# Crossing from attention to the MLP: order of weight loads, roundings and one bias addition

### What does this kernel compute?

```python
ln_out = layernorm(x, ln2_s, ln2_b)
q = ln_out @ w_q + b_q
k, v = jnp.split(encoder_states @ w_kv + b_kv, 2, axis=-1)
ctx = merge_heads(attention(split_heads(q), split_heads(k), split_heads(v), cross_mask))
x = x + ctx @ w_co + b_co
ln_out = layernorm(x, ln3_s, ln3_b)
mlp_out = gelu(ln_out @ w1 + b1) @ w2 + b2      # w1: 512 x 2048, w2: 2048 x 512
return x + mlp_out
```

### What was edited?

The requests of w1's chunks 0 to 2 move on GpSimd's queue from ahead of the wait for the last placed rows to behind it, where chunk 3's already was. ScalarE rounds the four chunks in pairs 4 to 7 of the last step instead of 2 to 5, and VectorE subtracts them in pairs 4 to 7 instead of 3 to 6. VectorE's subtraction of the first MLP input moves from pair 2 to pair 3. In the first MLP batch GpSimd adds b2 to the residual at m = 5 instead of m = 2.

```diff
@@ attention, gpsimd
         pool.wait_ge(v_summed, NT * G)
-        mlp.load_w(nc.gpsimd, 0)
-        mlp.load_w(nc.gpsimd, 1)
-        mlp.load_w(nc.gpsimd, 2)
+
         pool.wait_ge(stacked[0], stacked_by(G - 1))
         pool.wait_ge(stacked[1], stacked_by(G - 1))
-        mlp.load_w(nc.gpsimd, 3)
+        for c in range(4):
+            mlp.load_w(nc.gpsimd, c)
         mlp.round_y(pool, 0, 0)
         round_cx(G - 2)
         bias_res(G - 1)
@@ attention, scalar
                 if last and u == 1:
                     mlp.scale_y(act, 0)
-                if last and 2 <= u < 6:
-                    mlp.round_w(act, u - 2)
+                if last and u >= 4:
+                    mlp.round_w(act, u - 4)
@@ attention, vector
-                if last and u == 2:
+                if last and u == 3:
                     mlp.split_y(dve, 0, 0)
-                if last and 3 <= u < 7:
-                    mlp.split_w(dve, u - 3)
+                if last and u >= 4:
+                    mlp.split_w(dve, u - 4)
@@ mlp_section, gpsimd
             for m in range(M):
                 if not (first and m == 0):
                     round_g(pool, b, m)
-                if m == 2:
+                if m == (5 if first else 2):
                     pool.wait_ge(res_loaded, DMA * b + DMA)
                     if first:
                         pool.wait_ge(b2_loaded, DMA)
```

### Where does the old version spend its time?

How to read it: one execution, slowest core, us unless ns; L and a number is a source line. 1 busy time by engine, 2 the same in 40 slices (tenths; PEclk the granted TensorE clock), 3 DMA queues, 4 the chain that set the end, 5 groups by cost and what they waited for, 6 DMA issues and landing times. The chain is left out here.

```text
span 1843.7 us, 32773 instructions
## 1 busy us (share of the span) xinstructions
PE 1613.2 (87%) x11072; PEld 1116.5 (61%) x11072; DVE 1162.8 (63%) x2301; ACT 967.7 (52%) x2062; POOL 323.1 (18%) x337
## 2 busy tenths in 40 slices
PE   5899899977898899788999999957999899989993
PEld 4777777766777777567888888933333333323320
DVE  5777777786888888573222222337677778868752
ACT  3666666665766666562111111103566666656674
POOL 4011111111111111122222222210102212203112
PEclk9899999988999999879999999977999999999996
DMA  6334444454544444622101002262465556546511
GB/s 208 69 97 104 102 104 102 116 147 109 143 118 117 120 120 109 167 96 86 35 35 35 34 34 66 75 138 71 112 166 140 134 148 158 133 128 166 120 57 60
DMA packets 139696, 197.29 MB, mean 107 GB/s; under 512 B 20432, under 2 KB 72280, under 8 KB 139576
## 3 DMA queue, kind: packets, MB, share of 16 engines
q1 hardware_dynamic: 134136, 180.79, 37.8%
q0 software_dynamic: 3104, 10.49, 1.9%
q10 hardware_dynamic: 2336, 4.46, 0.8%
HBM read 93.75 MB, written 42.73 MB: 74 GB/s over the span
## 5 line engine op out<-in xcount | busy, mean ns | idle before, releaser
L2168 DVE TENSOR_REDUCE style_mx<-style_ps_a 128x2 f32<-128x1024 f32 x256 | 309.1, 1222 | 55.2 <-PE style_ps_a L2397 53.2
L2010 ACT ACTIVATE style_probs<-style_ps_s 128x1024 f32<-128x1024 f32 x256 | 261.6, 1022 | 136.2 <-PE style_ps_s L2421 121.2
L455 ACT ACTIVATE attn_sc<-attn_sc,attn_neg_max 128x256 f32<-128x256 f32 x512 | 254.5, 503 | 83.6 <-DVE attn_neg_max L613 82.2
L1180 DVE TENSOR_TENSOR mlp_g_lo<-mlp_g,mlp_g_hi 128x512 fp32r<-128x512 f32 x64 | 51.8, 809 | 273.6 <-POOL mlp_g_hi L1068 273.6
L613 DVE CUSTOM_DVE_ANT_0 attn_sc<-attn_sc,attn_mask_add 128x256 f32<-128x256 f32 x512 | 207.8, 461 | 18.4 <-DVE attn_sc L602 0.2
L1129 ACT ACTIVATE mlp_g<-mlp_ps_h,mlp_b_col 128x256 f32<-128x256 f32 x128 | 53.8, 472 | 299.1 <-PE mlp_ps_h L1246 299.1
L465 ACT ACTIVATE attn_probs_t<-attn_ps_t 128x1024 f32<-128x1024 f32 x128 | 131.1, 1024 | 141.8 <-PE attn_ps_t L826 141.6
L2421 PEld LDWEIGHTS style_ps_s<-style_q_stack,style_k_stack 51*128 51x128 f32 x512 | 49.0, 187 | 238.6 <-ACT style_probs L2010 208.5
L826 PE MATMUL attn_ps_t<-attn_ident,attn_sc 128*128 128x128 f32 x1024 | 140.1, 282 | 28.5 <-ACT attn_probs_t L465 28.5
L2421 PE MATMUL style_ps_s<-style_q_stack,style_k_stack 51*128 51x512 f32 x512 | 131.1, 508 | 37.6 <-ACT style_probs L2010 24.8
L602 DVE TENSOR_TENSOR attn_sc<-attn_ps_s,attn_mask_mul 128x1024 f32<-128x1024 f32 x128 | 155.7, 1217 | 0.5 <-PE attn_ps_s L814 0.4
(11 more groups left out here) (212 smaller groups left out, 3468.9 us busy)
## 6 DMA issues: line engine op xcount, KB each, us to landing
attn_q_stack<-attn_qk_hi SPq DMA_DIRECT2D x256, 64.0 KB, 2.1
attn_k_stack<-attn_qk_hi SPq DMA_DIRECT2D x240, 64.0 KB, 2.0
style_qk_rows<-style_qk_hi SPq DMA_DIRECT2D x28, 512.0 KB, 2.8
style_q_stack<-style_qk_rows SPq DMA_DIRECT2D x32, 384.0 KB, 6.8
style_k_stack<-style_qk_rows SPq DMA_DIRECT2D x32, 384.0 KB, 9.1
attn_q_stack<-attn_qk_lo SPq DMA_DIRECT2D x128, 64.0 KB, 2.0
x<-attn_x_res SPq DMA_DIRECT2D x16, 512.0 KB, 3.0
attn_k_stack<-attn_qk_lo SPq DMA_DIRECT2D x120, 64.0 KB, 2.0
```

Of the source, the lines that this page charges most:

```text
L455: nc.scalar.activation(sc[:, u % NS, h, t, :], sc[:, u % NS, h, t, :], ACT.Exp, bias=neg_max[:, u % NS, h, t:t + 1], scale=-1.0, accum_out ...
L2010: nc.scalar.activation(probs[:, hg % 2, 2 * m:2 * m + 2, i, :], ps_s[:, :, :], ACT.Exp, scale=SCALE).then_inc(exped, 1)
L2168: nc.vector.tensor_reduce(mx[:, 2 * (m % 2) + i, m // 2 % 4::4], ps_a[:, half_of(b, key), :, :], axis=AX.X, op=ALU.max).then_inc(turn_read, 1)
```

### What were the times without the change?

| what | value |
|---|---|
| median of three | 1842.96 us |
| the profiled execution's own time | 1845.48 us |
| its span in the profile | 1843.7 us |
| busy share: TensorE, VectorE, ScalarE, GpSimd | 87%, 63%, 52%, 18% |
| TensorE busy and granted clock, 698 to 756 us | 52.08 of 58.00 us, 1.00 |
| the same, 770 to 785 us | 2.24 of 15.00 us, 0.63 |
| the same, 785 to 800 us | 14.56 of 15.00 us, 0.69 |
| the same, 845 to 860 us | 5.83 of 15.00 us, 0.77 |
| k rows placed (64 KB), median from issue to landing | 2.0 us |
| rounding and subtraction of the first MLP input (`round_y`, `split_y`) | 1.06 and 1.23 us |
| statistics of the next MLP batch done | 844.2 us |
| its reciprocal deviation, two GpSimd instructions | 850.38 to 853.80 us |

### What was predicted before the run?

The prediction took two GpSimd waits, for the placed rows and the first residual's bias, to hold up the other engines between attention and MLP. Gains of 1.5, 6 and 1.5 us sum to 9 us: 1834 us, range 1827 to 1842.

### Did it help?

The kernel needs nearly the same time, 0.48% less.

The kernel after takes 1836.66 us (median of 16 runs, 1833.02 to 1841.39) beside 1846.06 us of the kernel before (16 runs too): ratio 0.9952, 95% interval 0.9942 to 0.9963. That is 9.4 us less. The profiled span went from 1843.7 to 1835.1 us.

The account below looks back on a forecast made before the run.

Parts of the forecast that it names:

- The wait for the bias row: First MLP batch: with the bias at the sixth pair, deviation at 847.6, normalised rows at 850 instead of later, 6 us won.
- The clock behind the shorter gap: Behind TensorE's gap ahead of the turn of x: a shorter gap spares some half-speed matmuls, 1.5 us by estimate.
- The wait for the placed rows: Last attention step: rows without chunks beside them arrive at 775.5, pair 4's masking starts at 781 instead of 789.30, 8.3 us won.
- the 1.5 us that the prediction kept: Last attention step: what remains of 8.3 us after three steps with rounding and split in series take about 25 instead of 18.14.
- The price that it named for late chunks: Last attention step: four roundings each wait 4 us more for late chunks, 16 us lost against 9 won, 1850 us; slower 0.05.

### Why was the prediction right in its sum, and which steps failed?

**The main cause is the late bias.** In the kernel before, GpSimd waits at the first MLP batch's third pair for the bias row, 17.25 us, and adds it at 847.38; behind that wait stand the roundings of the next hidden tiles and the reciprocal deviation of the next batch, and TensorE idles 9.17 us until the next batch's x is normalised and it can turn (transpose) it. With this one line moved and nothing else, the kernel took 1838.34 us beside 1846.49 (ratio 0.9956, 0.9941 to 0.9972), and the idle time fell to 2.75 us. With the whole change but this line, it took 1844.34 (0.9994, 0.9981 to 1.0006). The whole change measured 0.9952.

**The wait for the bias row.** The prediction gave it 6 us: normalised rows at 850, the turn of x right behind. Between attention's last projection and the first MLP store, the kernel before takes 55.30 us and the one after 49.08: 6.2 us. The size was right in this pair; between the whole change and the change without this line it is 7.5 us (56.55 against 49.08). The reason was only half of it. The prediction named the deviation as what the bias holds up, and treated the hidden tile as ready for VectorE's subtraction. With the deviation alone put ahead of the bias, x was turned at 856.38 and the time stayed (0.9993, 0.9976 to 1.0009). The rounding of the hidden tile is held up as well, and VectorE takes it first. The Trainium skill, page "PSUM — Partial Sum Buffer", section "Engine vs sequencer instructions", says that the queues of ScalarE, VectorE and GpSimd are strict FIFO. The trace of that kernel agrees: the deviation was ready at 845.9, yet VectorE idled 6.66 us on a subtraction that stands earlier in its order, and normalised at 855.24.

**The clock behind the shorter gap.** The prediction added 1.5 us for half-speed matmuls that would be spared. Between the traces of before and after that term did not appear. Stretches of 4 us behind the gap, first of the kernel before, then of the kernel after (stretch, its length, TensorE busy, weight loads, VectorE, ScalarE, GpSimd, granted clock, DMA share, GB/s):

```profile
852.00:856.00 4.00, 0.00 (x0) 0.00 (x0) 2.79 (x4) 0.00 (x0) 2.40 (x2) 0.54 0.00 0
856.00:860.00 4.00, 3.81 (x21) 3.85 (x22) 0.04 (x1) 0.00 (x0) 0.00 (x0) 0.61 0.18 40
```

```profile
848.00:852.00 4.00, 3.67 (x23) 3.70 (x24) 0.18 (x1) 0.00 (x0) 0.00 (x0) 0.70 0.31 112
852.00:856.00 4.00, 4.00 (x22) 3.59 (x22) 0.57 (x1) 2.21 (x6) 1.23 (x2) 0.87 0.05 19
```

The first matmuls after the shorter gap still ran at full speed (the eight transposes took 1.06 us, 1.94 in the kernel before), but then the clock fell as well, to a mean of 0.70 and 0.87. TensorE's busy time multiplied by the missing share of the clock is 1.5 us before and 1.6 us after. The same sum over stretches of 1 us is 1.5 (before), 2.3 and 2.5 us in the three traces with the bias at m = 2, and 1.7 (after), 1.7 and 1.5 us in the three with it at m = 5. From these means about 0.5 us is spared, by estimate, not 1.5.

**The wait for the placed rows.** The prediction said that requesting the weight chunks behind the placed rows of q and k wins 8.3 us at pair 4 (the fifth of the eight pairs of heads in the last attention step), and that 6.8 are given back because a chunk's rounding on ScalarE and its subtraction on VectorE then fall into one pair. The direction held, both sizes missed. Without the chunks beside them the rows were seen at 777.20, 3.8 us behind the end of their issue and not 2.0, and the first MLP input's subtraction took 2.05 us instead of 1.23; pair 4's masking came at 783.34, 6.0 us earlier than at 789.30 before. Three pairs then took 24.49 us instead of 18.14, 6.4 given back, and pair 7's masking started at 807.83 against 807.44. So the 1.5 us that the prediction kept were not there at that point. The price that it named for late chunks, 4 us at each of four roundings, was not paid: no rounding in pairs 4 to 7 shows a wait for its chunk, and the first starts at 787.46, right behind the exponentials.

About 0.6 us came back behind it, by a way that the prediction did not name. Before (first two rows) GpSimd's addition to attention's residual runs beside the first of VectorE's four reductions that follow pair 7's masking; after (last two rows) it has run earlier.

```profile
807.55 2.36 POOL L332 TENSOR_TENSOR attn_x_res<-attn_x_res,attn_bo_row 128x1024 f32<-128x1024 f32 x1 [17.26 <-DMA attn_x_res<-x]
808.81 1.38 DVE L613 CUSTOM_DVE_ANT_0 attn_sc<-attn_sc,attn_mask_add 128x256 f32<-128x256 f32 x1
```

```profile
803.01 2.35 POOL L332 TENSOR_TENSOR attn_x_res<-attn_x_res,attn_bo_row 128x1024 f32<-128x1024 f32 x1 [20.68 <-DMA attn_x_res<-x]
...
809.19 0.42 DVE L612 CUSTOM_DVE_ANT_0 attn_sc<-attn_sc,attn_mask_add 128x256 f32<-128x256 f32 x1
```

The reduction takes 0.42 us instead of 1.38, and the MLP's first hidden tile starts at 813.65 instead of 814.22. The kernel with the attention part alone has 0.42 and 813.62, that with the late bias alone 1.22 and 814.72.

That rounding and subtraction in series took the early start back was shown in the traces: with VectorE's subtractions one pair behind the roundings, pair 4 took 3.88 us instead of 8.27, pair 7's masking came 4.4 us earlier and attention's last projection 5.0 us earlier; the time was 1832.99 us, 3.7 under the change by the medians, with overlapping intervals (ratio to before 0.9936, 0.9914 to 0.9958).

**What makes up the 9.4 us.** The late bias is worth 6.2 and 7.5 us in the two compared pairs of traces and 8.2 by the medians of the kernel with it alone. The attention part can't be told from nothing by the times: its kernel has a median 2.2 us lower, and by the ratio's interval it lies between 3.5 us less and 1.1 us more. The traces of before and after stand 1.55 us apart when attention's last projection is summed, but the kernel with the late bias alone, whose attention part is that of before, gained 0.9 there too; its granted clock from 815 to 830 us was 0.98, as in the kernel after, and that of the profiled kernel before 0.89. From the last attention step's first masking until that projection is summed, the three traces with the old order of chunks, roundings and subtractions take 70.4 (before), 69.4 and 69.1 us, the two with the new order 68.9 (after) and 68.5. So the attention part is worth 0.2 to 1.9 us there, and part of the 1.55 us is the moment at which the clock recovered in that execution, not the change. The 0.8 us by which the two traces still differ lie behind the MLP's last store, where the code is the same: that stretch takes 627.1 to 628.7 us in the six traces, so it is scatter.

The forecast started from 1842.96 us, the median of the first three runs; all 16 have 1846.06, so what can be compared is the difference, 9 against 9.4 us. That it fits so well is partly luck. Of its three terms the bias (6 us) was confirmed; the attention's 1.5 us may be there, but is not shown; the clock's 1.5 us showed as nothing between before and after, and as about 0.5 by estimate over six traces. In the traces of before and after, whose spans differ by 8.6 us, it is scatter (0.8 us and part of the 1.55) that fills the sum; the medians add another 0.8 us.

### What carries over to other kernels?

Where an engine works in program order, put an addition that waits for a late load, and whose result is needed late, behind everything that the other engines wait for. Look at what stands behind a long wait even on a lightly loaded engine (GpSimd is busy 18% of the span before), and ask of each follower which consumer takes it first. When work is moved to later pairs, keep producer and consumer in different pairs: rounding and subtraction in one pair turned a pair of about 6 us into one of about 8.2 and gave an early start away. One profile of each kernel is not enough to credit a difference of 1 us near a clock recovery.

### What did the runs show of the hardware beside this?

VectorE and GpSimd hold each other up. Timeline of the kernel after: VectorE's subtraction of a hidden tile, 0.69 us where GpSimd does nothing beside it, beside the bias addition on GpSimd that started 0.07 us ahead of it and took 2.40.

```profile
855.43 2.88 DVE L1179 TENSOR_TENSOR mlp_g_lo<-mlp_g,mlp_g_hi 128x512 fp32r<-128x512 f32 x1 [7.24 <-POOL mlp_g_hi L1067]
```

It ends at 858.31, 0.55 us behind the end of the addition. The other way round, GpSimd's power instruction for the reciprocal deviation took 2.64 us beside VectorE's subtraction of a weight chunk, and 0.71 us in the kernel that made it ahead of the bias, while VectorE idled. The Trainium skill, page "SBUF — State Buffer", section "SBUF: two separate sides", describes a port pair that the two engines share as an exclusive lock, which a VectorE operation with two SBUF inputs holds against a GpSimd operation that reads SBUF; the one that comes second is blocked for the whole instruction. These rows agree. So an addition on GpSimd can cost VectorE time as well. At m = 5 the bias addition cost it 2.2 us (2.88 less 0.69), in a place where TensorE did not wait: it was busy 4.00 of 4.00 us from 856 to 860 and 15.00 of 15.00 us from 860 to 875. At m = 2, in the kernel before, it cost nothing, since VectorE idled until 850.34.
